# GRU recurrence ahead of attention: first input sums gate by gate, an early sigmoid table, W_k's split in halves, moved bias work and a moved wait

## Chip, cores and metric

One core of a Trainium2 chip runs the whole program in one launch. The time is device microseconds of that core, the median of several executions; lower is better.

## What is computed

The reference is a small network of four parts. The change touches the first one, a GRU over 256 time steps for 4 sequences of width 256, and the preparation of the attention that follows.

```
def cell(h, x):
    gi = x @ W_ih + b_ih
    gh = h @ W_hh + b_hh
    i_r, i_z, i_n = split(gi, 3);  h_r, h_z, h_n = split(gh, 3)
    r = sigmoid(i_r + h_r);  z = sigmoid(i_z + h_z)
    n = tanh(i_n + r * h_n)
    return (1 - z) * n + z * h
hs = scan(cell, cond_2048, x)                  # 256 steps, one after the other
x = x + causal_attention(hs, 16 heads of 128)  # q, k, v, out projections, bias bo
x = x + ffn(adaln_attention(x, cond_2048))     # 16 experts, top 4, and a shared one
```

## The kernel before

All four parts are blocks that follow one another: `gru_block`, `attention_block`, `adaln_block`, `ffn_block`. Matrices are used as two fp16 parts, a rounded one ("one" or "hi") and the rest that is left of it ("two" or "lo"); a product takes three of the four part products. The rounded part is made by ScalarE (ACT) with a Copy with a scale, or by GpSimd (POOL) with a scaling; the rest is made by VectorE (DVE) in `rest` (L414, one scalar_tensor_tensor recorded at L415) or by POOL in two instructions: a scaling into `wk_big` (L551) and a subtraction (L555).

**Loads.** SyncE (SP) issues all of them in one queue from L188 on: W_hh, x0 (the first 16 time steps of x), W_ih, cond, the bias rows, all of x, W_q, bk, W_k, and the weights of later blocks.

**Input sums.** The input part of the gates, x @ W_ih + b, is put into PSUM for 16 steps at a time (`inputs`, L223): 44 matmuls of 64 columns for the gate halves g = 0, 1 (r), 2, 3 (z), 4, 5 (n) and 6, 7 (the hidden bias of n). For the first 16 steps TensorE (PE) does them all at once before step 0 and waits for four things in `inputs_ready` (L238): a constant, the rest of x0, the bias rows, and the rest of all W_ih. For later blocks they are spread over the steps.

**A step** (written out per engine; t counts steps, k = t % 16). PE adds h @ W_hh for r, z and n (L247). ACT takes the sigmoid r (L352). DVE sums the two parts of z (z_sum, L469), then makes r * h_n + i_n with a scan (t_scan, L473). ACT takes the sigmoid z_gate (L355) and the tanh (L358). DVE multiplies z with h and -1 (the product, L476), makes the new state in fp16 with a scan (hq, L479), once more in fp32 (H, L481), and the fp16 part that is left of it (L484). PE's next step starts with hq. POOL copies the new state into `gp` (L543), which later projections read, and signals `h_stored`. DVE waits for `h_stored` of the step before at its step's end (L487), ahead of its key part (L492), so that the copy is done before the buffer of the state is written again.

**Beside the steps** each engine has other work in a fixed order. ACT: after its tanh, copies of x (t < 4), of W_k (t = 1 to 16, L395, which waits at t = 1 for W_k's load), of W_q (t = 4 to 19, L398), and from t = 16 on key and query readouts. DVE: ahead of z_sum, rests of x, of W_q (t = 5 to 20) and of the last 8 heads of W_k (t = 21 to 28), and `bk_scaled` at t = 15 (L467). POOL: after its copy, at even t from 2 to 16, the scaling and the subtraction for one of the first 8 heads of W_k; from t = 18 on a cast and a subtraction of the query (L574, L576); at even t from 40 to 58 the first attention weights; at t = 60 and 62 the output bias bo (L517 to L536): two memsets, two scalings of one row, then a scaling and a subtraction.

The only ACT table loads of the block are the one at the start and one ahead of the first sigmoid.

Of the kernel before, what the change touches and what calls it, by code (L numbers as in the profile page):

```python
# [12 lines left out]
P = 128  # L13
# [21 lines left out]
FIRST = 40  # L35
KSET = 8
# [39 lines left out]
def gru_block(nc, dram, wq, wq_part, gp, q_part, x1, adaln, attn, k_made, k_kept, k_out, load_ahead):  # L76
# [18 lines left out]
    with ExitStack() as ctx:  # L95
# [44 lines left out]
        bias_zero, inputs_ready = sem("bias_zero"), sem("inputs_ready")  # L140
        bias_one = sem("bias_one")
        x_one, x_ready = sem("x_one"), sem("x_ready")
        inputs_one, w_one_ready, w_ready = sem("inputs_one"), sem("w_one_ready"), sem("w_ready")
        wq_one, wq_ready, q_hi, q_split = sem("wq_one"), sem("wq_ready"), sem("q_hi"), sem("q_split")
        cleared = sem("cleared")
# [65 lines left out]
        def _(pe):  # L211
# [11 lines left out]
            def inputs(blk, n):  # L223

                g, k = places[n]
                if k == 0:
                    pe.matmul(sums_of(blk, g), bias[:, g * P:(g + 1) * P],
                              const[:].rearrange("p (b t) -> p b t", b=B), start=(g in (0, 2, 4)),
                              stop=False, skip_group_check=True)
                    return  # L230
                j, (w, x) = (k - 1) // 3, ((1, 0), (0, 0), (0, 1))[(k - 1) % 3]
# [3 lines left out]
                          start=False, stop=False, skip_group_check=True)  # L235
# [100 lines left out]
        def _(act):  # L336
            act.wait_ge(loaded["x0"], 16)
# [4 lines left out]
            nc.scalar.activation(flat(wih_part[:, 0]), flat(wih[:]), ACT.Copy,  # L342
                                 scale=WS).then_inc(inputs_one, 1)
# [3 lines left out]
            for t in range(T):  # L347
# [54 lines left out]
        def _(dve):  # L402
            nc.vector.memset(const[:], HS).then_inc(inputs_ready, 1)
# [10 lines left out]
            def rest(out, raw, scale, one):  # L414
# [5 lines left out]
                 x0_part[:, 0].rearrange("p j b t -> p (j b t)")).then_inc(inputs_ready, 1)  # L420
# [15 lines left out]
            dve.wait_ge(inputs_one, 2)  # L436
            rest(flat(wih_part[:, 1]), flat(wih[:]), WS, flat(wih_part[:, 0])).then_inc(inputs_ready, 1)
            dve.wait_ge(w_one_ready, 1)
            rest(flat(w_two[:]), flat(whh[:]), WS, flat(w_one[:])).then_inc(w_ready, 1)
            for t in range(T):  # L440
                bp, k, cur = t // QB % 2, t % QB, t % 2
                nxt = 1 - cur
                if B <= t - 1 < B + H1:
                    c = t - 1 - B
                    dve.wait_ge(wq_one, c + 1)
# [19 lines left out]
                if t == QB - 1:  # L465
# [12 lines left out]
                dve.wait_ge(h_in, 2 * t + 2)  # L478
                nc.vector.tensor_tensor_scan(hq[:, nxt, 0, :], times, add, 0.0,  # L479
# [6 lines left out]
                if t:  # L486
                    dve.wait_ge(h_stored, t)  # L487
# [10 lines left out]
        def _(pool):  # L498
# [18 lines left out]
            def bo_first_part():  # L517
                bo_part = attn["bo_part"]
                pool.wait_ge(attn["const_in"], 64)
                nc.gpsimd.memset(attn["ones"][:], OS).then_inc(bo_made, 1)  # L520
                nc.gpsimd.memset(bo_part[:], 0.0).then_inc(bo_made, 1)
                for n, row in enumerate((0, 32)):
                    pool.wait_ge(bo_made, 2 + n)
# [16 lines left out]
            for t in range(T):  # L540
# [24 lines left out]
                if t == FIRST + 20:  # L565
                    bo_first_part()
# [1467 lines left out]
```

## Time and profile before

| | |
|---|---|
| median of 3 runs | 1024.78 us (1024.45 to 1024.91) |
| the profiled execution | 1024.19 us, its span 1022.4 us |
| PE busy | 943.9 us (92%) |
| DVE busy | 693.8 us (68%) |
| ACT busy | 596.4 us (58%) |
| POOL busy | 570.7 us (56%) |
| mean granted TensorE clock | 0.767 |

Span is the time from the first to the last instruction; the rest of an execution's own time lies around it. A granted clock of 1.00 is TensorE at 2.4 GHz, 0.50 at 1.2 GHz. PE is the matmuls, PEld the weight loads beside them. Times in rows are microseconds from the start of the span. Spans on POOL are rough.

### The profile page before, as it was taken

How to read it: one execution, taken by the hardware profiler on the slowest of the kernel's cores; microseconds unless marked ns; L12 is line 12 of the kernel's file. 1: busy time of each engine (PE TensorE's matmuls, PEld its weight loads, DVE VectorE, ACT ScalarE, POOL GpSimd, SP SyncE). 2: the span in 40 equal slices, each digit the busy share in tenths (PEclk: the TensorE clock that was granted, in tenths of full speed). 3: DMA queues.
4: the chain of work that ended last, by engine and by line, in shares of the span. 5: the costliest groups of instructions: out<-in, count | busy, mean ns of one | idle time of the engine just before them, and what ended most of it. 6: DMA issues, size and time to landing. Idle time of an engine off the chain costs nothing. (4 is left out here: it accounts for less than half of the span.)

```text
span 1022.4 us, 37630 instructions
## 1 busy us (share of the span) xinstructions
PE 943.9 (92%) x14984; PEld 757.0 (74%) x14984; DVE 693.8 (68%) x2749; ACT 596.4 (58%) x2047; POOL 570.7 (56%) x1251
## 2 busy tenths in 40 slices
PE   3899999999999999998999999767898999999997
PEld 3789999999999999986888888635455565656564
DVE  4887777777777777774767667757773666656665
ACT  4666666666666666665777777647874423232332
POOL 1466766666666666665777766268002455556552
PEclk9555555555555555557999999979999999999999
DMA  8101111111111110113222231010000143334431
GB/s 364 44 14 24 24 24 21 22 20 24 24 24 25 24 24 16 22 24 100 71 72 71 72 134 51 2 40 1 2 2 1 47 122 119 124 108 125 119 118 42
DMA packets 79801, 58.97 MB, mean 58 GB/s; under 512 B 64886, under 2 KB 70776, under 8 KB 79116
## 3 DMA queue, kind: packets, MB, share of 16 engines
q1 hardware_dynamic: 79628, 56.58, 19.5%
q8 instruction: 119, 1.95, 0.8%
q14 instruction: 54, 0.44, 0.2%
HBM read 47.33 MB, written 8.98 MB: 55 GB/s over the span
## 5 line engine op out<-in xcount | busy, mean ns | idle before, releaser
L543 POOL COPY gp<-hq 128x16 f16<-128x16 f16 x256 | 67.5, 264 | 158.8 <-DVE hq L484 158.7
L576 POOL TENSOR_TENSOR q_part<-q_raw,q_part 128x64 f16<-128x64 f32 x238 | 113.5, 477 | 19.3
L319 PE MATMUL gq<-gp,wq_part 128*128 128x64 f16 x1428 | 121.0, 242 | 0.0
L247 PE MATMUL gr<-hq,w_one 128*128 128x4 f16 x2048 | 118.1, 166 | 0.2 <-DVE hq L484 0.2
L1924 POOL TENSOR_SCALAR w_hi<-wf_ffn 128x512 f16<-128x512 f32 (+1 forms) x56 | 29.6, 529 | 157.2 <-POOLq L1158 69.9
L303 PE MATMUL gq<-gp,raws 128*128 128x64 f16 x1440 | 115.3, 237 | 0.0
L1850 ACT ACTIVATE h_hi<-hT 128x512 f16<-128x512 f32 x56 | 35.2, 629 | 129.7 <-DVE hT L1902 129.7
L574 POOL CAST q_part<-q_raw 128x64 f16<-128x64 f32 x238 | 110.1, 463 | 0.5
L352 ACT ACTIVATE r_scan<-gr 128x8 f32<-128x8 f32 x256 | 46.1, 180 | 106.4 <-PE gr L247 106.0
L319 PEld LDWEIGHTS gq<-gp,wq_part 128*128 128x128 f16 x1428 | 94.8, 132 | 0.0
L247 PEld LDWEIGHTS gr<-hq,w_one 128*128 128x128 f16 x2048 | 94.1, 104 | 0.4 <-DVE hq L484 0.4
L469 DVE TENSOR_REDUCE z_sum<-gz 128x8 f32<-128x16 f32 x256 | 44.7, 175 | 72.9 <-PE gz L247 72.7
L1086 POOL TENSOR_SCALAR probs<-probs,rinv 128x128 f32<-128x128 f32 (+1 forms) x128 | 52.8, 425 | 66.8 <-DVE rinv L1002 66.8
L1768 PE MATMUL fb<-y_hi,w_hi 128*128 128x512 f16 x224 | 84.9, 379 | 0.1
L1768 PE MATMUL fb<-y_lo,w_hi 128*128 128x512 f16 x224 | 84.9, 379 | 0.0
L1768 PE MATMUL fb<-y_hi,w_lo 128*128 128x512 f16 x224 | 84.9, 379 | 0.0
L303 PEld LDWEIGHTS gq<-gp,raws 128*128 128x128 f16 x1440 | 82.7, 122 | 0.0
L247 PE MATMUL gr<-hq,w_two 128*128 128x4 f16 x1024 | 68.9, 172 | 12.7 <-DVE hq L479 10.5
L247 PEld LDWEIGHTS gr<-hq,w_two 128*128 128x128 f16 x1024 | 47.5, 107 | 43.3 <-DVE hq L479 30.2
L355 ACT ACTIVATE z_gate<-z_sum 128x8 f32<-128x8 f32 x256 | 53.4, 209 | 39.2 <-DVE z_sum L469 4.6
L918 ACT ACTIVATE probs<-k_made,least 128x128 f32<-128x128 f32 (+1 forms) x128 | 57.2, 447 | 31.9 <-DVE least L994 31.9
L375 ACT ACTIVATE q_raw<-gq,shared 128x64 f32<-128x64 f32 x238 | 74.5, 313 | 0.1
(260 smaller groups left out, 2958.3 us busy)
## 6 DMA issues: line engine op xcount, KB each, us to landing
wf_ffn<-in_wf SPq DMA_DIRECT2D x28, 384.0 KB, 3.2
k_kept<-k_made SPq DMA_DIRECT2D x60, 128.0 KB, 2.8
kh<-k_kept SPq DMA_DIRECT2D x16, 480.0 KB, 3.6
raw_attn<-in_pairs SPq DMA_DIRECT2D x8, 770.0 KB, 4.5
cw_of<-cw_rows SPq DMA_DIRECT2D x9, 512.0 KB, 3.8
shared<-in_wq SPq DMA_DIRECT2D x1, 2056.0 KB, 11.3
q_part<-in_wk SPq DMA_DIRECT2D x1, 2048.0 KB, 15.3
cw_of<-cw_rows SPq DMA_DIRECT2D x4, 448.0 KB, 3.9
```

The source lines that it names most:

```text
L247: mm = pe.matmul(out, w[:, j, rows], src, start=False, stop=False, skip_group_check=True)
L303: mm = pe.matmul(q_bank[1 - t % 2][:, B * QB:2 * B * QB] .rearrange("p (b t) -> p b t", b=B), wk_part[:, w, k, j * P:(j + 1) * P], gp[:, g ...
L319: mm = pe.matmul(q_bank[t % 2][:, 0:B * QB].rearrange("p (b t) -> p b t", b=B), wq_part[:, w, c, j * P:(j + 1) * P], gp[:, g, j, :, h * QB ...
L352: nc.scalar.activation(r_scan[:, 2::3], R[bp][:, k * 8:(k + 1) * 8], ACT.Sigmoid, scale=1.0 / GS).then_inc(t_in, 1)
L355: nc.scalar.activation(z_gate[:], z_sum[:], ACT.Sigmoid, scale=1.0 / GS).then_inc(z_ready, 1)
L375: nc.scalar.activation(q_raw[:, m % 2, :], q_bank[t % 2][:, 0:B * QB], ACT.Identity, bias=wq[:, c, J * P:J * P + 1], scale=1.0 / GS).then_ ...
L543: nc.gpsimd.tensor_copy(gp[:, :, :, :, t].rearrange("p q j b -> p q (j b)"), hq[:, nxt, :, 2::3]).then_inc(h_stored, 1)
L574: nc.gpsimd.tensor_copy(q_part[:, 0, h, :, :, c], src).then_inc(q_hi, 1)
L576: nc.gpsimd.tensor_tensor(q_part[:, 1, h, :, :, c], src, q_part[:, 0, h, :, :, c], ALU.subtract).then_inc(q_split, 1)
L918: a = nc.scalar.activation(probs[:, u % 2, c], logits[:, u % 2, c], ACT.Exp, bias=least[:, u % 2, tc:tc + 1], scale=-1.0, accum_out=rsum[: ...
L1086: a = nc.gpsimd.tensor_scalar(probs[:, u % 2, c], probs[:, u % 2, c], rinv[:, u % 2, tc:tc + 1], 0.0, ALU.mult, ALU.add)
L1768: mm = pe.matmul(dst[:], w[:, c % 2, cols], y[:, j, halves[hf]], start=(n == 0), stop=(n == 3 * J - 1))
```

## The change

Six edits in `gru_block`. The order of the first input sums becomes all of r, then z, then n, with the bias sums last, and PE waits gate by gate; W_ih is cast and split in three parts of 512 elements. A sigmoid of one column runs on ACT ahead of everything, on a cleared z_sum. POOL's subtraction for W_k is split in two halves of 128 elements, one in an even step and one in the odd one behind it. The last 5 heads of W_q's rounded part go from ACT (t = 15 to 19) to POOL (odd t from 7 to 15). The splits of bo go from POOL to DVE (t = 60, 62, 64), their memsets to t = 38 on POOL, and `bk_scaled` goes from t = 15 to t = 5. DVE's wait for `h_stored` goes from the end of a step to ahead of the hq scan, one step later.

```diff
+WQ_ACT = 11
...
-                if k == 0:
+                if k == 6:
                     pe.matmul(sums_of(blk, g), bias[:, g * P:(g + 1) * P],
...
-            places = [(g, k) for g in range(8) for k in range(7 if g < 6 else 1)]
-            pe.wait_ge(inputs_ready, 4)
-            for n in range(len(places)):
+            places = [(g, k) for g in range(6) for k in range(6)] + [(g, 6) for g in range(8)]
+            firsts = [(g, 0) for g in (0, 2, 4)]
+            pe.wait_ge(wih_ready, 1)
+            for n, (g, k) in enumerate(places):
+                if k == 0 and g % 2 == 0:
+                    pe.wait_ge(wih_ready, g // 2 + 2)
+                if (g, k) == (0, 6):
+                    pe.wait_ge(bias_ready, 2)
                 inputs(0, n)
...
         def _(act):
+            act.wait_ge(bias_one, 1)
+            nc.scalar.activation(z_gate[:, 0:1], z_sum[:, 0:1], ACT.Sigmoid)
             act.wait_ge(loaded["x0"], 16)
...
             act.wait_ge(loaded["wih"], 16)
-            nc.scalar.activation(flat(wih_part[:, 0]), flat(wih[:]), ACT.Copy,
-                                 scale=WS).then_inc(inputs_one, 1)
+            for g in range(3):
+                cols = slice(g * D, (g + 1) * D)
+                nc.scalar.activation(wih_part[:, 0, :, cols], wih[:, :, cols], ACT.Copy,
+                                     scale=WS).then_inc(inputs_one, 1)
...
-                        act.wait_ge(inputs_ready, 4)
+                        act.wait_ge(wih_ready, 4)
...
-                if B <= t < B + H1:
+                if B <= t < B + WQ_ACT:
                     nc.scalar.activation(wq_part[:, 0, t - B], wq[:, t - B, 0:J * P], ACT.Copy,
                                          scale=WS).then_inc(wq_one, 1)
...
-            dve.wait_ge(loaded["bias"], 32)
-            dve.wait_ge(bias_zero, 2)
-            for row in (0, 32):
-                nc.vector.tensor_scalar(bias[row:row + 2, :], bias_raw[row:row + 2, :], WS, None,
-                                        ALU.mult).then_inc(bias_one, 1)
-            dve.wait_ge(bias_one, 2)
-            rest(bias[32:34, :], bias_raw[32:34, :], WS, bias[32:34, :]).then_inc(inputs_ready, 1)
             dve.wait_ge(loaded["cond"], 16)
...
-            dve.wait_ge(inputs_one, 2)
-            rest(flat(wih_part[:, 1]), flat(wih[:]), WS, flat(wih_part[:, 0])).then_inc(inputs_ready, 1)
+            for g in range(3):
+                cols = slice(g * D, (g + 1) * D)
+                dve.wait_ge(inputs_one, 2 + g)
+                rest(wih_part[:, 1, :, cols], wih[:, :, cols], WS, wih_part[:, 0, :, cols]).then_inc(wih_ready, 1)
+                if g == 0:
+                    dve.wait_ge(loaded["bias"], 32)
+                    dve.wait_ge(bias_zero, 2)
+                    for row in (0, 32):
+                        nc.vector.tensor_scalar(bias[row:row + 2, :], bias_raw[row:row + 2, :], WS, None,
+                                                ALU.mult).then_inc(bias_one, 1)
+            dve.wait_ge(bias_one, 3)
+            rest(bias[32:34, :], bias_raw[32:34, :], WS, bias[32:34, :]).then_inc(bias_ready, 1)
...
-                    dve.wait_ge(wq_one, c + 1)
+                    dve.wait_ge(*((wq_one, c + 1) if c < WQ_ACT else (wq_late, c + 1 - WQ_ACT)))
...
+                if t == FIRST + 20:
+                    dve.wait_ge(attn["const_in"], 64)
+                    dve.wait_ge(bo_made, 2)
+                if t in (FIRST + 20, FIRST + 22):
+                    row = 16 * (t - FIRST - 20)
+                    nc.vector.tensor_scalar(attn["bo_part"][row:row + 1, :], attn["bo"][row:row + 1, :], OS, None,
+                                            ALU.mult).then_inc(bo_made, 1)
+                if t == FIRST + 24:
+                    dve.wait_ge(bo_made, 4)
+                    row = attn["bo_part"][32:33, :]
+                    rest(row, attn["bo"][32:33, :], OS, row).then_inc(attn["bo_ready"], 1)
...
-                if t == QB - 1:
+                if t == B + 1:
                     dve.wait_ge(loaded["wk"], 32)
                     nc.vector.tensor_scalar(bk_scaled[:], bk[:], KS * HS, None, ALU.mult).then_inc(bk_ready, 1)
...
                 dve.wait_ge(h_in, 2 * t + 2)
+                if t >= 2:
+                    dve.wait_ge(h_stored, t - 1)
                 nc.vector.tensor_tensor_scan(hq[:, nxt, 0, :], times, add, 0.0,
                                              ALU.mult, ALU.add).then_inc(h_one, 1)
...
-                if t:
-                    dve.wait_ge(h_stored, t)
                 if t >= QB:
...
-            def bo_first_part():
...
-            def bo_second_part():
...
-                if t % 2 == 0 and 2 <= t < 2 + H1:
-                    h = t // 2 - 1
...
-                    nc.gpsimd.tensor_tensor(wk_part[:, 1, h], wk_big[:], wk_part[:, 0, h],
-                                            ALU.subtract).then_inc(wk_ready, 1)
+                if 2 <= t < 2 + H1:
+
+                    h, half = t // 2 - 1, slice(t % 2 * P, (t % 2 + 1) * P)
+                    if t % 2 == 0:
...
+                    a = nc.gpsimd.tensor_tensor(wk_part[:, 1, h, half], wk_big[:, half], wk_part[:, 0, h, half],
+                                                ALU.subtract)
+                    if t % 2:
+                        a.then_inc(wk_ready, 1)
+                        c = WQ_ACT + h - 2
+                        if 0 <= h - 2 and c < H1:
+                            if h == 2:
+                                pool.wait_ge(loaded["wq"], 16)
+                            nc.gpsimd.tensor_scalar(wq_part[:, 0, c], wq[:, c, 0:J * P], WS, 0.0,
+                                                    ALU.mult, ALU.add).then_inc(wq_late, 1)
...
-                if t in (FIRST + 20, FIRST + 22):
-                    pool.wait_ge(h_stored, t + 1)
-                if t == FIRST + 20:
-                    bo_first_part()
-                if t == FIRST + 22:
-                    bo_second_part()
+                if t == FIRST - 2:
+                    nc.gpsimd.memset(attn["ones"][:], OS).then_inc(bo_made, 1)
+                    nc.gpsimd.memset(attn["bo_part"][:], 0.0).then_inc(bo_made, 1)
```

## Rows read from the trace of the kernel before

**Rows 1.** Busy time of each engine in a steady stretch, last the granted clock and DMA.
```profile
200.00:300.00 100.00, 100.00 (x2505) 93.57 (x2503) 72.33 (x412) 65.63 (x294) 62.23 (x176) 0.50 0.14 23
```
**Rows 2.** Timeline of DVE in a steady step (start, length), and its hq scans.
```profile
301.08 0.21 DVE L479 TENSOR_TENSOR_SCAN hq<-new_scan 128x24 f16<-128x24 f32 x1
301.42 0.17 DVE L484 TENSOR_TENSOR hq<-H,hq 128x8 f16<-128x8 f32 x1
301.51 0.28 DVE L492 SCALAR_TENSOR_TENSOR k_made<-gq,bk_scaled,k_made 128x64 f16<-128x64 f32 x1
...
302.54 0.18 DVE L476 TENSOR_TENSOR new_scan<-z_gate,H 128x16 f32<-128x16 f32 x1
302.79 0.21 DVE L479 TENSOR_TENSOR_SCAN hq<-new_scan 128x24 f16<-128x24 f32 x1
...
L479 DVE TENSOR_TENSOR_SCAN hq<-new_scan x256: 206/208/570, 19.9 to 461.5; 128x24 f16<-128x24 f32 x128
```
**Rows 3.** Timeline of the start, up to the hq scan of step 2.
```profile
12.44 1.75 DVE L415 SCALAR_TENSOR_TENSOR w_two<-raws,w_one 128x1536 f16<-128x1536 f32 x1
17.21 0.29 PE L247 MATMUL gr<-hq,w_two 128*128 128x4 f16 x4
17.89 1.28 ACT L352 ACT_TABLE_LOAD   x1 [7.95 <-PE gr L247]
19.19 0.18 ACT L352 ACTIVATE r_scan<-gr 128x8 f32<-128x8 f32 x1
19.89 0.21 DVE L479 TENSOR_TENSOR_SCAN hq<-new_scan 128x24 f16<-128x24 f32 x1 [0.21 <-ACT new_scan L358]
23.43 0.21 DVE L479 TENSOR_TENSOR_SCAN hq<-new_scan 128x24 f16<-128x24 f32 x1
```
**Rows 4.** W_k: its issue, its time to landing (last number), and ACT's copies.
```profile
4.64 0.45 SPq L198 DMA_DIRECT2D q_part<-in_wk  x1
...
q_part<-in_wk SPq DMA_DIRECT2D x1, 2048.0 KB, 15.3
...
21.97 0.40 ACT L395 ACTIVATE raws<-q_part 128x256 f16<-128x256 f32 x1
...
28.94 0.40 ACT L395 ACTIVATE raws<-q_part 128x256 f16<-128x256 f32 x1
29.25 0.40 ACT L398 ACTIVATE wq_part<-shared 128x256 f16<-128x256 f32 x1
```
**Rows 5.** Timelines of POOL and of DVE where they meet.
```profile
24.87 0.41 POOL L551 TENSOR_SCALAR wk_big<-q_part 128x256 f32<-128x256 f32 x1
...
25.02 0.28 DVE L476 TENSOR_TENSOR new_scan<-z_gate,H 128x16 f32<-128x16 f32 x1 [0.16 <-ACT z_gate L355]
...
28.88 0.67 POOL L555 TENSOR_TENSOR raws<-wk_big,raws 128x256 f16<-128x256 f32 x1
...
29.07 0.54 DVE L479 TENSOR_TENSOR_SCAN hq<-new_scan 128x24 f16<-128x24 f32 x1
...
95.82 0.47 POOL L576 TENSOR_TENSOR q_part<-q_raw,q_part 128x64 f16<-128x64 f32 x1
...
95.88 0.33 DVE L476 TENSOR_TENSOR new_scan<-z_gate,H 128x16 f32<-128x16 f32 x1
...
300.62 0.48 POOL L576 TENSOR_TENSOR q_part<-q_raw,q_part 128x64 f16<-128x64 f32 x1
```
**Rows 6.** Timeline of DVE in step 15.
```profile
47.63 0.65 DVE L467 TENSOR_SCALAR bk_scaled<-bk 128x16 f32<-128x16 f32 x1
48.20 0.16 DVE L469 TENSOR_REDUCE z_sum<-gz 128x8 f32<-128x16 f32 x1
```
**Rows 7.** Timeline of DVE, steps 59 to 64.
```profile
125.73 0.21 DVE L479 TENSOR_TENSOR_SCAN hq<-new_scan 128x24 f16<-128x24 f32 x1
...
135.53 0.21 DVE L479 TENSOR_TENSOR_SCAN hq<-new_scan 128x24 f16<-128x24 f32 x1
```
**Rows 8.** The waits that became instructions of their own at L491.
```profile
L491 DVEq EVENT_SEMAPHORE  x240: 21/21/21, 51.1 to 461.9; - x120
```

More of the change, by code:

```diff
@@ L225, in inputs @@
                 g, k = places[n]
-                if k == 0:
+                first = (g, k) in firsts
+                if k == 6:
                     pe.matmul(sums_of(blk, g), bias[:, g * P:(g + 1) * P],
-                              const[:].rearrange("p (b t) -> p b t", b=B), start=(g in (0, 2, 4)),
+                              const[:].rearrange("p (b t) -> p b t", b=B), start=first,
                               stop=False, skip_group_check=True)
                     return
-                j, (w, x) = (k - 1) // 3, ((1, 0), (0, 0), (0, 1))[(k - 1) % 3]
+                j, (w, x) = k // 3, ((1, 0), (0, 0), (0, 1))[k % 3]
                 src = x0_part[:, x, j] if blk == 0 else \
@@ L234, in inputs @@
                 pe.matmul(sums_of(blk, g), wih_part[:, w, j, g * P:(g + 1) * P], src,
-                          start=False, stop=False, skip_group_check=True)
-            places = [(g, k) for g in range(8) for k in range(7 if g < 6 else 1)]
-            pe.wait_ge(inputs_ready, 4)
-            for n in range(len(places)):
+                          start=first, stop=False, skip_group_check=True)
+            places = [(g, k) for g in range(6) for k in range(6)] + [(g, 6) for g in range(8)]
[6 more added lines that the diff above has]
+                    pe.wait_ge(bias_ready, 2)
                 inputs(0, n)
@@ L402, in _ @@
         def _(dve):
-            nc.vector.memset(const[:], HS).then_inc(inputs_ready, 1)
+            nc.vector.memset(z_sum[:], 0.0).then_inc(bias_one, 1)
+            nc.vector.memset(const[:], HS).then_inc(bias_ready, 1)
             nc.vector.memset(r_scan[:], 0.0).then_inc(cleared, 1)
@@ L515, in first_weights @@
                                             attn["w_first"][:, n, 0, half], ALU.subtract).then_inc(first_written, 1)
-            def bo_first_part():
[L518 to L523, printed above, removed]
-                    nc.gpsimd.tensor_scalar(bo_part[row:row + 1, :], attn["bo"][row:row + 1, :], OS, 0.0,
-                                            ALU.mult, ALU.add).then_inc(bo_made, 1)
-                pool.wait_ge(bo_made, 4)
-            def bo_second_part():
-                bo_part = attn["bo_part"]
-                pool.wait_ge(first_written, 10)
-                nc.gpsimd.tensor_scalar(wk_big[32:33, :], attn["bo"][32:33, :], OS, 0.0,
-                                        ALU.mult, ALU.add).then_inc(bo_made, 1)
-                pool.wait_ge(bo_made, 5)
-                nc.gpsimd.tensor_tensor(bo_part[32:33, :], wk_big[32:33, :], bo_part[32:33, :],
-                                        ALU.subtract).then_inc(attn["bo_ready"], 1)
-                pool.wait_ge(attn["bo_ready"], 1)
             nc.gpsimd.memset(bias_raw[:], 0.0).then_inc(bias_zero, 1)
@@ L544, in _ @@
                                       hq[:, nxt, :, 2::3]).then_inc(h_stored, 1)
[L545 to L556 removed]
+                if 2 <= t < 2 + H1:
+                    h, half = t // 2 - 1, slice(t % 2 * P, (t % 2 + 1) * P)
+                    if t % 2 == 0:
+                        if h == 0:
+                            pool.wait_ge(loaded["wk"], 32)
+                        else:
+                            pool.wait_ge(wk_ready, h)
+                        nc.gpsimd.tensor_scalar(wk_big[:], wk[:, h], KS, 0.0, ALU.mult, ALU.add) \
+                            .then_inc(wk_written, 1)
+                        pool.wait_ge(wk_one, h + 1)
+                        pool.wait_ge(wk_written, h + 1)
+                    a = nc.gpsimd.tensor_tensor(wk_part[:, 1, h, half], wk_big[:, half], wk_part[:, 0, h, half],
[8 more added lines that the diff above has]
+                                                    ALU.mult, ALU.add).then_inc(wq_late, 1)
                 if t == FIRST:
```

15 lines of the change are left out of this document (4 added, 11 removed).

## The prediction

> **What bounds the kernel now.** I read the views in the order in which they narrow the question: the stretches by time, the timeline of one even step, the timeline of the start, the DMA issues, and then the steps that took longer than the rest. The first trap is TensorE: in 200 to 300 us it is recorded as busy all the time at a granted clock of 0.50, that is at 1.2 GHz [rows 1]. It does not bound the steps. The step runs through four engines in turn, and its length is the distance of two hq scans: 302.79 - 301.08 = 1.707 us [rows 2]. 254 distances (steps 2 to 255) make the recurrence. It ends with the last hq scan at 461.5 [rows 2], and what follows waits for it. So whatever is saved on that chain, or before its first link, comes off the total, and nothing else of the edit does.
>
> Where is the chain longer than 1.707? In the first twenty steps, where hq scans are stretched or start late [rows 5, 6], and from step 59 (125.73) to step 64 (135.53), where it is 9.80 instead of 8.54: 1.26 us too much [rows 7]. The long steady part has nothing to gain.
>
> **Start.** Before, TensorE waits for the rest of all W_ih, the last thing DVE does ahead of W_hh's rest (w_two, 12.44 to 14.19). Then come 44 sums, and step 0 starts at 17.21; ACT loads a table at 17.89, and the first sigmoid runs at 19.19, 1.30 later [rows 3]. After, the sums of a gate need a third of W_ih, and those of r and z run while DVE works on. DVE's total work ahead of w_two is the same, so w_two is ready near 14.2 as before, and by then the sums are nearly through: step 0 starts 17.21 - 14.2 = 3.0 us earlier. The dummy pulls the sigmoid's load to where the block's first one stood, at the very start, which takes up to 1.3 off step 0's sigmoid. Together some 4.2 us.
>
> I do not book those 4.2. What is late next is W_k. ACT, in step 1, waits for it before the first W_k copy, and r of step 2 is queued behind. The transfer is issued at 4.64 and takes 15.3 us: it lands at 19.94 [rows 4]. Before, that copy ran at 21.97, so the wait was free. Moved up by 4.2 it would stand at 17.8, so it stops ACT. From the rows: the copy starts at about 19.98 (a few hundredths for the release), ACT's next instruction starts 0.31 after it (28.94 to 29.25) [rows 4], so r of step 2 is at 20.29; from a sigmoid r that finds its other inputs ready to the hq scan is 19.89 - 19.19 = 0.70 [rows 3]. Scan of step 2: 20.99 instead of 23.43, **2.44 saved**. The order of the DMA queue is untouched, so the landing should stay. Bounds: 0 if the landing came as much later, 4.2 if it did not bind. The 2 us of slack mean that errors in my start-up times, the table load among them, cost nothing.
>
> **W_k's split.** POOL's subtraction over 256 elements starts at 28.88; the hq scan, 0.21 long when clean, starts at 29.07 and takes 0.54 [rows 5]. It got its turn at 29.40, which is 0.52 after POOL's start, and lost 0.33. The same happens in steps 7, 9, 11, 13 and 17 (0.33 to 0.36 each), and once to the subtraction of step 3. With 64 elements the turn comes sooner: POOL at 95.82, the product at 95.88 takes 0.33 instead of 0.18, so its turn came at 96.03, 0.21 after the start [rows 5]. Half a head is 128 elements; on the line between, 0.31. That hits the scan by 0.12 instead of 0.33. Over five steps 5 x 0.21 = 1.07 (the last one had lost more); on steps 3 and 4 I take 0.08, because the second half, behind the copy of step 3, will touch the next product. Bounds for a half: 0.21 (as 64 elements, no hit) and 0.52 (as a whole head, nothing won).
>
> In odd steps the second half starts behind the copy into gp, about 1.04 after a scan, and its turn ends by 1.35; the next product of z stands at 1.45. No hit, with 0.10 to spare. But in steps 7 to 15 a W_q scaling follows it on POOL. It cannot start before that product is through, so it starts some 0.07 before the next hq scan. A POOL scaling over 256 elements lets go 0.25 after its start (24.87, and the product at 25.02 takes 0.28 instead of 0.18) [rows 5]. Cost 0.19 each, five times: **-0.95**. So the halving is nearly paid back by the W_q heads that POOL takes over.
>
> **bk_scaled and ACT's five copies.** In step 15 bk_scaled starts at 47.63, takes 0.65 because POOL holds the port, and z_sum comes at 48.20 [rows 6]. Without it z_sum stands at 47.63, and everything after it moves with it: 0.57. The W_q rest that waits for ACT stays. In step 5 the same scaling now meets POOL's wk_big and makes z_sum about 0.26 late, but there the late scan is no longer hit: 0 net, bounds -0.3 and +0.2. The W_q copies of ACT in steps 15 to 19 made DVE's rest late: they are worth 0.18, 0.11 and 0.04 in steps 16, 19 and 20, together 0.33.
>
> **Bias of the output.** POOL's bo work in steps 60 to 62 costs 1.26 up to step 64 [rows 7]. After, DVE does two scalings over one row and one rest, after its key part (301.51 + 0.28 = 301.79), with only z_sum and t_scan, of about 0.2 each, still to come before the product at 302.54 [rows 2]; each fits, but pushes POOL's cast back by up to 0.2, and the 64-element subtraction normally lets go just before the product. I charge 0.1 each for two steps, and 0.1 for the memsets in step 38. 1.26 - 0.3 = **0.96**, bounds 0.5 and 1.26.
>
> **The moved wait.** The hq scan now has two waits. Where two are written, the one written last becomes an instruction of its own ahead (240 of 21 ns at L491, which is the second of its pair), and the first stays on the instruction [rows 8]. Here the last is h_stored, two steps old and long met. From one instruction through such a wait to the next is 301.42 to 301.51, 0.09, and the scan has 302.79 - 302.54 = 0.25 after the product [rows 2]: 0. The key part has one wait less, and is not on the path: 0.
>
> **Sum:** 2.44 + 0.08 + 1.07 - 0.95 + 0.57 + 0.33 + 0.96 = 4.50. The profiled execution took 1024.19, so 1019.7; the median of the runs is 0.6 above it, so on that scale 1024.8 - 4.5 = **1020.3 us**.
>
> **A rule against the change.** The rows say that POOL lets the port go before its recorded end: the 64-element subtraction at 300.62 lasts 0.48, and the product at 302.54 - 1.71 = 300.83, inside it, takes its usual 0.18 in every steady step [rows 2, 5]. The Trainium skill (SBUF — State Buffer, Who interferes with whom) says that a DVE instruction with two SBUF inputs and a GpSimd instruction that reads SBUF exclude each other, and that the loser is blocked until the other's whole instruction is over. The exclusion agrees with the trace, the whole length does not.
>
> **Rivals.** (1) The port is held for the whole of the half subtraction. Between 0.48 for 64 and 0.67 for 256 elements [rows 5] a half lasts about 0.54. It then blocks the scan by 0.35, as much as now, and in odd steps the product by 0.13, eight times: 1.07 + 0.08 of gain go and 1.0 is lost, total gain 2.4, 1022.4. By the skill's rule this is what would happen. The unstretched product of every steady step speaks against: chance 0.13. (2) W_k's landing does not bind, as when ACT's wait is met sooner than I read: gain 4.5 - 2.44 + 4.2 = 6.3, 1018.5. Against it is the DMA row; chance 0.08. (3) The slower one: at L479 the instruction put ahead waits for h_in, and the scan stands behind it. Then each step pays the 21 ns and the dispatch, some 0.055 by the pair above, and 254 x 0.055 = 14 us make 1020.3 + 14 = 1034. From 18 ns a step on the gain is gone, from 26 on it is slower by over 0.2%. All pairs that I found have the other order: 0.07. (4) The change does not do what it says: a second table load stays at step 0. It costs 1.3 of the 2 us of slack, 0 in all; it is part of the forecast. The forecast itself has 0.62; the last 0.10 are collisions of POOL and DVE at other places, and the clock changes after the recurrence, within 0.2% either way.
>
> **Numbers.** From the bounds, a gain of 2.6 to 6.8 takes in most of rivals 1 and 2: 1018.0 to 1022.2. 0.2% is 2.05 us, about what a measurement can tell. Faster: 0.62 + 0.08 + half of rival 1 + 0.04 = 0.80; slower 0.08; same 0.12.
>
> **What would show it.** A first step near 14 instead of 17.2, no table load there, and an idle ACT before the first W_k copy at 19.98; r of step 2 near 20.3. Half subtractions beside hq scans of 0.33 instead of 0.54; scans of 0.4 in steps 8 to 16; step 15 near 2.2 us; steps 60 to 64 near 8.8 in all. Wrong would be a steady distance other than 1.707, a copy of W_k before 19.9, or a last hq scan later than 458.

## The result, and the profile after

| | before | after |
|---|---|---|
| median of 5 runs | 1024.45 us (1020.25 to 1024.91) | 1018.48 us (1016.18 to 1020.58) |
| the profiled execution | 1024.19, span 1022.4 | 1020.58, span 1018.8 |
| last hq scan | 461.52 | 457.18 |
| from it to the end of the span | 560.9 | 561.6 |

The ratio of after to before is 0.9953, with an interval of 0.9933 to 0.9972: 4.8 us faster by the ratio (2.9 to 6.9), 6.0 by the medians. Forecast were 1020.3 and a gain of 4.50 up to the last hq scan; that scan came 461.52 - 457.18 = 4.34 earlier. What follows it, called the tail below, took 560.9 and 561.6 in these two executions, and between 556.5 and 563.0 over the fourteen kernels profiled here, none of which edits that part. That spread is larger than the whole change, so below the parts are read from distances of hq scans, and times only where several rounds were run.

The steady part, in the same three views as [rows 1, 2]: the busy time of a stretch, DVE in a steady step, and the summary of the hq scans.

```profile
200.00:300.00 100.00, 100.00 (x2515) 93.69 (x2512) 72.28 (x410) 65.31 (x293) 62.74 (x177) 0.50 0.15 24
...
300.17 0.21 DVE L510 TENSOR_TENSOR_SCAN hq<-new_scan 128x24 f16<-128x24 f32 x1
...
301.88 0.21 DVE L510 TENSOR_TENSOR_SCAN hq<-new_scan 128x24 f16<-128x24 f32 x1
...
L510 DVE TENSOR_TENSOR_SCAN hq<-new_scan x256: 206/208/453, 15.6 to 457.2; 128x24 f16<-128x24 f32 x128
```

301.88 - 300.17 = 1.71: the step is what it was, and TensorE is still at 1.2 GHz. The longest scan is now 453 ns instead of 570. The start, which answers to [rows 3, 4]: its timeline, then the time of W_k's transfer.

```profile
0.73 1.28 ACT L348 ACT_TABLE_LOAD   x1 [0.73 <-PEq L2040]
2.03 0.20 ACT L348 ACTIVATE z_gate<-z_sum 128x1 f32<-128x1 f32 x1
4.62 0.45 SPq L201 DMA_DIRECT2D q_part<-in_wk  x1
12.32 1.76 DVE L430 SCALAR_TENSOR_TENSOR w_two<-raws,w_one 128x1536 f16<-128x1536 f32 x1
14.83 0.18 ACT L366 ACTIVATE r_scan<-gr 128x8 f32<-128x8 f32 x1 [4.75 <-PE gr L257]
20.11 0.42 ACT L409 ACTIVATE raws<-q_part 128x256 f16<-128x256 f32 x1 [2.36 <-DMA q_part<-in_wk]
20.43 0.16 ACT L366 ACTIVATE r_scan<-gr 128x8 f32<-128x8 f32 x1
21.11 0.21 DVE L510 TENSOR_TENSOR_SCAN hq<-new_scan 128x24 f16<-128x24 f32 x1 [0.21 <-ACT new_scan L372]
...
q_part<-in_wk SPq DMA_DIRECT2D x1, 2048.0 KB, 15.5
```

The first sigmoid runs at 14.83 instead of 19.19. Then ACT stands idle for 2.36 at the first W_k copy, until the transfer has landed (4.62 + 15.5 = 20.1), and of the 4.36 won, 2.32 are left at the hq scan of step 2 (23.43 to 21.11).

Where the rest went is a table. Each column is the time between the hq scans of two steps, in us; the first is the start of that of step 2, the last that of step 255. It has the kernels of the experiments too; 40-59 is left out.

| kernel | step 2 | 2-4 | 4-14 | 14-15 | 15-20 | 20-28 | 28-40 | 59-64 | 64-255 | last |
|---|---|---|---|---|---|---|---|---|---|---|
| before | 23.43 | 3.93 | 18.76 | 2.73 | 9.48 | 13.90 | 20.49 | 9.80 | 325.99 | 461.52 |
| after | 21.11 | 3.67 | 18.24 | 1.91 | 9.18 | 14.22 | 20.64 | 9.23 | 325.99 | 457.18 |
| wk_first | 19.31 | 3.67 | 18.23 | 1.91 | 9.18 | 13.90 | 20.66 | 9.21 | 326.06 | 455.18 |
| no_dummy | 21.18 | 3.67 | 18.24 | 1.90 | 9.19 | 14.23 | 20.65 | 9.23 | 326.02 | 457.38 |
| first_plain | 20.32 | 3.66 | 18.26 | 1.91 | 9.20 | 13.91 | 20.65 | 9.25 | 326.03 | 456.27 |
| wait_swapped | 21.20 | 3.87 | 18.88 | 1.90 | 9.53 | 14.94 | 21.39 | 9.55 | 339.88 | 474.98 |
| whole_heads | 21.15 | 3.91 | 18.86 | 1.91 | 9.67 | 14.41 | 20.67 | 9.23 | 326.03 | 458.84 |
| wq_on_act | 21.02 | 3.67 | 17.67 | 1.92 | 9.55 | 14.25 | 20.65 | 9.23 | 326.05 | 457.05 |
| wait_back | 20.83 | 3.73 | 17.97 | 1.92 | 8.95 | 14.08 | 20.65 | 9.21 | 326.01 | 456.35 |
| four_waits | 20.84 | 3.70 | 18.18 | 1.90 | 8.94 | 14.55 | 20.63 | 9.22 | 328.11 | 459.08 |
| twelve_waits | 21.07 | 3.70 | 18.11 | 1.91 | 8.95 | 14.22 | 20.84 | 9.22 | 326.02 | 457.26 |
| bo_ahead | 21.08 | 3.66 | 18.24 | 1.90 | 9.20 | 14.25 | 20.64 | 8.65 | 326.25 | 456.90 |
| side_work | 19.84 | 3.69 | 17.99 | 1.92 | 8.75 | 13.69 | 20.49 | 8.65 | 326.18 | 454.26 |
| all_side | 19.26 | 3.66 | 17.85 | 1.71 | 8.96 | 13.68 | 20.50 | 8.64 | 326.16 | 453.50 |

Clean, 4-14 would be 10 x 1.707 = 17.07. What it takes beyond that comes from meetings of DVE and POOL, in which one of the two holds the other up; they are shown here for steps 7 to 9, first DVE, then POOL.

```profile
30.17 0.29 DVE L510 TENSOR_TENSOR_SCAN hq<-new_scan 128x24 f16<-128x24 f32 x1
30.78 0.43 DVE L430 SCALAR_TENSOR_TENSOR wq_part<-shared,wq_part 128x256 f16<-128x256 f32 x1
31.70 0.34 DVE L505 TENSOR_TENSOR new_scan<-z_gate,H 128x16 f32<-128x16 f32 x1
33.78 0.45 DVE L510 TENSOR_TENSOR_SCAN hq<-new_scan 128x24 f16<-128x24 f32 x1
...
29.94 0.45 POOL L565 TENSOR_TENSOR raws<-wk_big,raws 128x128 f16<-128x128 f32 x1
30.82 0.49 POOL L551 COPY gp<-hq 128x16 f16<-128x16 f16 x1 [0.43 <-DVE hq L515]
31.61 0.40 POOL L573 TENSOR_SCALAR wq_part<-shared 128x256 f16<-128x256 f32 x1
33.74 0.43 POOL L565 TENSOR_TENSOR raws<-wk_big,raws 128x128 f16<-128x128 f32 x1
```

A half subtraction begun 0.23 ahead of the scan stretches it from 0.21 to 0.29, one begun 0.04 ahead to 0.45. DVE's turn is the moment from which it would have taken its usual time. The scan's turn comes 30.17 + 0.29 - 0.21 - 29.94 = 0.31 after POOL's start in the one, 33.78 + 0.45 - 0.21 - 33.74 = 0.28 in the other. The W_q scaling, begun 0.09 ahead of the product, stretches that from 0.18 to 0.34: its turn comes 31.70 + 0.34 - 0.18 - 31.61 = 0.25 after.

DVE in step 15, answering to [rows 6]; then three places that cost something new: step 20 (from DVE), step 27 and step 62 (POOL and DVE).

```profile
43.93 0.42 DVE L430 SCALAR_TENSOR_TENSOR wq_part<-shared,wq_part 128x256 f16<-128x256 f32 x1 [0.39 <-ACT wq_part L412]
44.27 0.17 DVE L498 TENSOR_REDUCE z_sum<-gz 128x8 f32<-128x16 f32 x1
...
53.66 0.18 DVE L505 TENSOR_TENSOR new_scan<-z_gate,H 128x16 f32<-128x16 f32 x1 [0.27 <-ACT z_gate L369]
54.11 0.21 DVE L510 TENSOR_TENSOR_SCAN hq<-new_scan 128x24 f16<-128x24 f32 x1 [0.27 <-DVE new_scan L505]
...
66.03 0.47 POOL L591 TENSOR_TENSOR q_part<-q_raw,q_part 128x64 f16<-128x64 f32 x1
66.04 0.39 DVE L505 TENSOR_TENSOR new_scan<-z_gate,H 128x16 f32<-128x16 f32 x1
...
126.21 0.46 POOL L589 CAST q_part<-q_raw 128x64 f16<-128x64 f32 x1
126.23 0.58 DVE L478 TENSOR_SCALAR bo_part_attn<-bo_attn 1x256 f16<-1x256 f32 x1
126.85 0.17 DVE L498 TENSOR_REDUCE z_sum<-gz 128x8 f32<-128x16 f32 x1
```

In step 15 nothing stands between the rest and z_sum any more. In step 20 the scan starts 54.11 - 53.66 - 0.18 = 0.27 behind the product's end, where 0.04 is usual, and nothing in the rows explains it; four_waits below does.

### The profile page after: what moved, and what is told of

It reads as the page before. It is cut to its first block and busy times, and to the rows that moved or that the text cites. A ratio compares the mean times of both kernels' runs of the same rounds, so it can differ in the third digit from the quotient of the medians.

```text
span 1018.8 us, 37639 instructions
## 1 busy us (share of the span) xinstructions
PE 945.0 (93%) x14984; PEld 756.8 (74%) x14984; DVE 693.8 (68%) x2755; ACT 594.2 (58%) x2044; POOL 572.8 (56%) x1260
## 6 DMA issues: line engine op xcount, KB each, us to landing
q_part<-in_wk SPq DMA_DIRECT2D x1, 2048.0 KB, 15.5
```

## Experiments

Each diff is against the changed kernel unless it says otherwise. A kernel that was run once is read by its hq scans alone.

**wk_first**: does W_k's landing bind? W_k's load goes ahead of W_q's.

```diff
+            sp.dma_start(wq, dram["wq"]).then_inc(loaded["wq"], 16)      # behind W_k's load
-            sp.dma_start(wq, dram["wq"]).then_inc(loaded["wq"], 16)      # ahead of it
```

> The changed kernel with bk and W_k issued ahead of W_q; nothing else. If W_k's landing is what holds step 2, W_k lands near 15 us and ACT no longer stands still: the hq scan of step 2 comes at 17.35 + 1.76 = 19.1 instead of 21.11, and the last one at 455.2 instead of 457.18; the whole is 2.0 us shorter than the changed kernel. W_q, needed in step 4 at about 22.8, lands near 20 and costs nothing. If something else holds step 2 (the clock, the copies of x), the scan stays at 21.1.

The timeline of ACT and of DVE, and the transfer:

```profile
17.90 0.40 ACT L409 ACTIVATE raws<-q_part 128x256 f16<-128x256 f32 x1
18.50 0.18 ACT L366 ACTIVATE r_scan<-gr 128x8 f32<-128x8 f32 x1 [0.20 <-PE gr L257]
...
19.31 0.21 DVE L510 TENSOR_TENSOR_SCAN hq<-new_scan 128x24 f16<-128x24 f32 x1
...
q_part<-in_wk SPq DMA_DIRECT2D x1, 2048.0 KB, 10.9
```

No idle time stands before the copy any more, and r of step 2 waits for TensorE. Step 2 comes 1.80 earlier, though the first sigmoid ran 0.26 later in this execution (15.09 for 14.83). The last scan comes 2.00 earlier, the number that was expected, but 0.32 of it arise in 20-28 (see below). Over 5 rounds: 1017.61 us, ratio to before 0.9950 (0.9927 to 0.9974). That is not apart from the changed kernel's ratio: 2 us are within what the tail moves. So the landing bound step 2, shown by the scans; that the total follows is not resolved.

**no_dummy** and **first_plain** take the early sigmoid out, the one from the changed kernel, the other from wk_first.

```diff
-            act.wait_ge(bias_one, 1)
-            nc.scalar.activation(z_gate[:, 0:1], z_sum[:, 0:1], ACT.Sigmoid)
```

> The changed kernel without the early sigmoid, so that the table is loaded ahead of step 0's sigmoid. If the load is absorbed by the wait for W_k, the first sigmoid comes 1.3 us later (16.1 instead of 14.83), and the hq scan of step 2 stays at 21.1. If the early load is worth something in this kernel, that scan comes up to 1.3 later, at 22.4.

> W_k ahead of W_q and no early sigmoid: the table is loaded ahead of step 0's sigmoid. If the load is worth 1.3 us as soon as W_k's landing no longer binds, the hq scan of step 2 comes at 19.31 + 1.3 = 20.6, where with the load but without this order it was at 21.18 and with the early load it made no difference. If it is worth nothing, 19.3.

ACT and DVE of no_dummy, then of first_plain:

```profile
14.96 1.28 ACT L364 ACT_TABLE_LOAD   x1 [4.72 <-PE gr L257]
16.26 0.18 ACT L364 ACTIVATE r_scan<-gr 128x8 f32<-128x8 f32 x1
20.18 0.42 ACT L407 ACTIVATE raws<-q_part 128x256 f16<-128x256 f32 x1 [1.03 <-DMA q_part<-in_wk]
...
21.18 0.21 DVE L508 TENSOR_TENSOR_SCAN hq<-new_scan 128x24 f16<-128x24 f32 x1 [0.21 <-ACT new_scan L370]
```

```profile
14.82 1.28 ACT L364 ACT_TABLE_LOAD   x1 [4.73 <-PE gr L257]
16.12 0.18 ACT L364 ACTIVATE r_scan<-gr 128x8 f32<-128x8 f32 x1
...
20.32 0.21 DVE L508 TENSOR_TENSOR_SCAN hq<-new_scan 128x24 f16<-128x24 f32 x1
```

In no_dummy the first sigmoid is 1.43 late and step 2 only 0.07: the idle time before the copy shrinks from 2.36 to 1.03 instead. In this change the early table is worth nothing. Behind an early W_k the scans of step 2 differ by 20.32 - 19.31 = 1.01. Of the load's own price, 16.12 - 14.82 = 1.30 on an ACT that had been idle for 4.73, the 0.26 by which wk_first itself started later is missing there. The Trainium skill (ScalarE: Activation LUTs, What ACT_TABLE_LOAD costs) gives 2.66 for a switch to another set of functions, 1.28 for the load and 1.38 for a drain; the 1.28 of the load agree, the drain's part does not show here.

**wait_swapped** writes the two waits ahead of the hq scan the other way round: rival 3, made on purpose.

```diff
-                dve.wait_ge(h_in, 2 * t + 2)
                 if t >= 2:
                     dve.wait_ge(h_stored, t - 1)
+                dve.wait_ge(h_in, 2 * t + 2)
```

> The changed kernel with the two waits of the hq scan written in the other order, h_stored first. If the wait written last becomes the instruction ahead, that one now waits for h_in and the scan is dispatched behind it: tanh to hq scan goes from 250 ns to about 305 in each step, the steady distance from 1.707 to 1.76, 254 x 0.055 = 14 us more, a total near 1033. If the order does not matter, the distance stays 1.707.

DVE in a steady step, and the separate waits in this kernel (254, as in the changed one):

```profile
302.05 0.18 DVE L505 TENSOR_TENSOR new_scan<-z_gate,H 128x16 f32<-128x16 f32 x1
302.37 0.21 DVE L510 TENSOR_TENSOR_SCAN hq<-new_scan 128x24 f16<-128x24 f32 x1
...
L509 DVEq EVENT_SEMAPHORE  x254: 21/21/21, 21.1 to 474.9; - x127
```

The scan starts 0.32 behind the product's start instead of 0.25; from the tanh's start to the scan's it is 319 ns instead of 250 (medians from step 70 on). That is 69 ns, where 55 had been booked. The last scan came at 474.98, 17.8 later than in the changed kernel: 254 x 0.069 = 17.5. Over 3 rounds 1037.61 us, ratio 1.0152 (1.0122 to 1.0183). So the order of two lines decides between a gain of 5 and a loss of 15 us, and the rule read from [rows 8] holds.

**wait_back** puts the wait for `h_stored` back to the step's end.

```diff
-                if t >= 2:
-                    dve.wait_ge(h_stored, t - 1)
...
+                if t:
+                    dve.wait_ge(h_stored, t)
                 if t >= QB:
```

> The changed kernel with the wait for h_stored put back to the end of the step, ahead of the key part. If the move is worth nothing, as I predicted, steady steps stay at 1.707 and the last hq scan stays within 0.4 us of 457.18 (steps 27 and 28, which lost 0.17 each by a meeting of a few ns, may fall either way). If DVE's side work gained from it, scans before step 28 come up to 1 us later.

DVE, then POOL, in steps 7 and 8, which answer to the rows of the changed kernel above:

```profile
30.67 0.46 DVE L430 SCALAR_TENSOR_TENSOR wq_part<-shared,wq_part 128x256 f16<-128x256 f32 x1
31.53 0.29 DVE L505 TENSOR_TENSOR new_scan<-z_gate,H 128x16 f32<-128x16 f32 x1
...
30.66 0.26 POOL L551 COPY gp<-hq 128x16 f16<-128x16 f16 x1 [0.43 <-DVE hq L513]
31.39 0.40 POOL L573 TENSOR_SCALAR wq_part<-shared 128x256 f16<-128x256 f32 x1
```

With the wait at the step's end, DVE's next W_q rest starts just behind POOL's copy (30.66, 30.67), and the copy takes 0.26. With the wait moved, the rest is under way first (30.78, copy at 30.82) and the copy takes 0.49. Counted from the scan before, POOL's half subtractions and its scaling into `wk_big` are then some 0.2 later, its W_q scaling 0.04. So the scaling starts nearer to the product and the next half subtraction nearer to the scan: 0.34 for the product of step 8 against 0.29 here, and 0.45 for the scan of step 9 against 0.29. The table has the price: 0.27 in 4-14, 0.23 in 15-20 (all of it in step 20), 0.14 in 20-28. From step 2 to the last scan it is 436.07 against 435.52, 0.55 (at most 0.4 had been expected). Its one time, 1021.11, says nothing, its tail being the longest of all (563.0).

**whole_heads** subtracts a whole head in the even steps again.

```diff
-                    a = nc.gpsimd.tensor_tensor(wk_part[:, 1, h, half], wk_big[:, half], wk_part[:, 0, h, half],
-                                                ALU.subtract)
+                    if t % 2 == 0:
+                        nc.gpsimd.tensor_tensor(wk_part[:, 1, h], wk_big[:], wk_part[:, 0, h],
+                                                ALU.subtract).then_inc(wk_ready, 1)
                     if t % 2:
-                        a.then_inc(wk_ready, 1)
```

> The changed kernel with W_k's subtraction over whole heads again, in even steps; the W_q scalings stay on POOL in odd steps. If the halving works by letting go of the port sooner, hq scans of odd steps are stretched to 0.54 again (0.33 each); the W_q scaling now starts right behind the copy, lets go before the product and hits nothing: steps 4 to 14 take 17.07 + 0.27 + 4 x 0.33 = 18.7 instead of 18.24. If the port were held for the whole instruction either way, both kernels would lose the same and 18.24 would stay.

POOL and DVE in step 7:

```profile
30.46 0.69 POOL L566 TENSOR_TENSOR raws<-wk_big,raws 128x256 f16<-128x256 f32 x1
...
30.69 0.53 DVE L510 TENSOR_TENSOR_SCAN hq<-new_scan 128x24 f16<-128x24 f32 x1
```

The scan is 0.53 again, the turn 0.55 after POOL's start. Up to step 20 the halves are worth 0.24 + 0.62 + 0.49 = 1.35. This undoes rival 1: with the same operations around it, a half keeps DVE off for 0.3, a whole head for 0.55, each less than its recorded length.

**wq_on_act** leaves all 16 W_q heads on ACT.

```diff
-WQ_ACT = 11
+WQ_ACT = 16
```

> The changed kernel with all 16 W_q copies on ACT again; the halves of W_k stay. If POOL's W_q scalings are what the halving was paid back with, steps 8, 10, 12 and 14 lose their lateness: from the hq scan of step 4 to that of step 14 it is 17.8 us instead of 18.24, while from step 14 to 20 about 0.2 come back through ACT (11.3 instead of 11.09). Net last scan 0.2 to 0.3 earlier than in the changed kernel, after allowing for W_k's landing. If the scalings do no harm, step 4 to 14 stays at 18.24 and the whole gets 0.2 later.

4-14 gains 0.57, and 15-20 loses 0.37. From step 2 to 28 the two kernels differ by 0.16, to the disadvantage of POOL: what the change gives to POOL is no gain at all. The row of the scaling that meets the product of step 8 (31.61) shows why. At the last scan 0.13 are left of it, where 0.2 to 0.3 had been expected. With one execution each that is not clear of chance: the last scans of no_dummy and of the changed kernel differ by 0.20.

**four_waits** and **twelve_waits** ask what the 0.23 of step 20 is. The scan starts 0.26 to 0.27 behind the product's end there in all seven kernels with the moved wait in this order, whose step 2 lies anywhere from 19.31 to 21.18, so it doesn't hang on the time. (In wait_swapped it is 0.48.) Waits that are long met go in at the end of step 3, or of steps 3, 5 and 7.

```diff
+                if t == 3:                   # twelve_waits: if t in (3, 5, 7)
+                    for _ in range(1):
+                        for name, count in (("x0", 16), ("wih", 16), ("cond", 16), ("bias", 32)):
+                            dve.wait_ge(loaded[name], count)
```

> The changed kernel with four more waits on DVE at the end of step 3, each long met. They leave nothing out. In all eight kernels with the moved wait, the hq scan of step 20 starts 0.26 to 0.27 behind the end of the product, where with the wait at the step's end it starts 0.04 behind; no row of DVE, ACT or POOL differs otherwise. Theory A: it is something at a fixed place of DVE's instruction stream (the stream is handed on in pieces), so four instructions more in front move it: step 20 comes back to 1.92 as in the kernel with the wait put back, and the 0.23 appears elsewhere or falls into idle time. Theory B: it belongs to step 20's own pattern (the product late, its two waits behind it): step 20 stays at 2.15. Either way the last hq scan moves by no more than 0.4 from 457.2.

> The same with four such waits at the end of each of steps 3, 5 and 7. Theory A: step 20 at 1.92 again, and if the 0.23 shows anywhere, one or two steps earlier than step 20. Theory B: step 20 at 2.15. Four waits of 21 ns each cost at most 0.1 a step where they stand, ahead of DVE's W_q rest, whose start they may push back by that much.

Step 20 took 1.91 and 1.92 instead of 2.15: theory A. In the trace, 24 and 28 separate waits precede its scan instead of 22, so fewer instructions were added than written, and they were enough. But the 0.4 that I allowed the last scan was wrong. In twelve_waits the gap shows later, in steps 34 and 50; in four_waits it shows in steps 66, 82, 98 and so on to 242, every 16th. DVE in step 66:

```profile
134.13 0.18 DVE L505 TENSOR_TENSOR new_scan<-z_gate,H 128x16 f32<-128x16 f32 x1
134.56 0.21 DVE L510 TENSOR_TENSOR_SCAN hq<-new_scan 128x24 f16<-128x24 f32 x1 [0.25 <-ACT new_scan L372]
```

Twelve such steps of 1.885 instead of 1.707 make 2.1, and 64-255 takes 328.11 instead of 325.99.

The traces say where the places are. Count DVE's recorded instructions from the first one, separate waits included. The late scan of step 20 is number 192 in every kernel that has it; the late ones are numbers 320 and 448 in twelve_waits, and 576, 704, 832 and so on to 1984 in four_waits. All are 64 more than a multiple of 128, and a steady step has 8 such instructions, so the place returns every 16 steps. It shows only where that number falls right behind a separate wait: the instruction then starts 0.42 to 0.44 behind the wait. In wait_back number 192 is the scan of step 20 as well, but no separate wait stands ahead of it, and it is on time. In side_work and all_side, described below, number 704 and every 128th behind it is the key part, which is off the chain. DVE of side_work in steps 81 and 82:

```profile
157.27 0.21 DVE L484 TENSOR_TENSOR_SCAN hq<-new_scan 128x24 f16<-128x24 f32 x1
157.69 0.28 DVE L525 SCALAR_TENSOR_TENSOR k_made<-gq,bk_scaled,k_made 128x64 f16<-128x64 f32 x1
...
158.98 0.21 DVE L484 TENSOR_TENSOR_SCAN hq<-new_scan 128x24 f16<-128x24 f32 x1
159.75 0.28 DVE L525 SCALAR_TENSOR_TENSOR k_made<-gq,bk_scaled,k_made 128x64 f16<-128x64 f32 x1 [0.26 <-issue]
```

The key part starts 0.77 behind its scan instead of 0.42, in step 82 and every 16th up to 242, and costs nothing. So DVE stops for some 0.35 at these places, of which 0.2 showed in the scans. Behind each of the late instructions, 0.65 to 0.73 after its start, the trace has a DMA packet of 8 KB of the kind "instruction". That fits a program that is handed to the engine in pieces of 128 such instructions; why the handing on stops the engine no row shows.

**bo_ahead** moves DVE's bo work from ahead of z_sum to ahead of the key part.

```diff
-                if t == FIRST + 20:          # and the blocks for t = +20, +22, +24 ahead of z_sum's wait
...
+                if t == FIRST + 20:          # the same blocks behind the state's rest
```

> The changed kernel with DVE's three bo instructions moved ahead of the key part of the same step's end, directly behind the fp16 rest of the state. If they cost because POOL's copy and cast take the port before them (step 62: issued 0.02 us behind the cast, 0.58 long instead of 0.35), they now start before the copy, end in time for z_sum, and steps 59 to 64 take 8.7 instead of 9.24. If their own length is what costs, it stays near 9.2.

59-64 falls from 9.23 to 8.65, but step 65 takes 0.22 of it. At the old place the scaling ahead of step 62's z_sum was caught by POOL's cast (126.21 and 126.23 above): it took 0.58, z_sum came at 126.85, and that step took 2.04.

**side_work** puts these together. Against the changed kernel: W_k's load first; DVE's small scalings (`bk_scaled`, `gain` and those of bo) behind the state's rest, ahead of the key part, with the wait for `h_stored` ahead of them; `gain`, which the changed kernel makes at steps 20 and 22 ahead of z_sum, ten steps later; `bk_scaled` at step 4; bo's memsets at the program's start; bo's rest in two halves. **all_side** adds W_q on ACT and DVE's W_q and W_k rests one step later.

```diff
-                if B <= t - 1 < B + H1:
-                    c = t - 1 - B
+                if B <= t - 2 < B + H1:
+                    c = t - 2 - B
```

> What the runs so far recommend, on top of the changed kernel: W_k ahead of W_q in the queue, the wait for h_stored back at the step's end, the small DVE scalings (bk_scaled, gain, bo) issued directly behind the state's rest and ahead of the key part, gain ten steps later where no head rest stands beside it, bo's rest in two halves, POOL's two memsets of bo in its idle time at the start. If side work costs only by where it meets POOL, steps 4 to 14 take 17.7 us, 18 to 28 take 17.1 instead of 18.07, 28 to 40 20.5 instead of 20.64, 59 to 64 8.6, and the last hq scan comes at 453.0, 4.2 before the changed kernel and 8.5 before the kernel before: a ratio near 0.992. If the side work costs by its own length, the last scan stays near 454.6.

> The same with W_q's copies all on ACT, as before the change, and DVE's rests of W_q and W_k one step later, so that ACT's copy is always a step ahead. If POOL's scalings are the worse place and ACT's copies cost only because DVE waited for them, steps 4 to 14 take 17.4, 14 to 18 take 7.0 instead of 7.24, and the last scan is at 452.6, 0.4 before the other one. If ACT's copies hold up r or z_gate by themselves, it is later than the other one by 0.2 or more.

| 5 rounds | median | ratio to before |
|---|---|---|
| side_work | 1016.72 us | 0.9929 (0.9915 to 0.9942) |
| all_side | 1015.99 us | 0.9921 (0.9902 to 0.9941) |

Their last hq scans stand at 454.26 and 453.50, 2.9 and 3.7 ahead of the changed kernel's, where 4.2 and 4.6 had been expected. Side_work's whole start was 0.5 to 0.6 later than that of wk_first and all_side in this execution; from step 2 on it and all_side differ by 0.18 only. The table shows where: step 2, 20-28, 28-40 and 59-64, and in all_side step 15 at a clean 1.71. side_work loses in steps 8 and 10 (1.98 each), where its scaling now meets the product from nearer; all_side has the scan of every odd step from 7 to 15 stretched to 0.38 instead. `gain` was moved along with the rest, and no run separates what its place is worth. Both beat before clearly; against the changed kernel they were not run side by side.

## Why the prediction was right, and where it was not

**Start**, right. Said was 2.44 with the scan at 20.99; it was 2.32 and 21.11. The copy began 0.13 later (20.11 for 19.98), the 0.31 from the copy to r measured 0.32, the 0.70 from r to the scan 0.68. wk_first shows that the landing binds, no_dummy that the table load lies in the slack, as rival 4 had it.

**W_k's split**, right, if small: 1.07 + 0.08 were booked, whole_heads measures 1.35. A half's turn comes 0.28 to 0.31 after its start, as the line between 64 and 256 elements gave it. Rival 1, the port held to the end of a half (0.43 to 0.45 here), is out, and so is the whole-instruction rule of the Trainium skill (SBUF — State Buffer, Who interferes with whom) as to its length; that the two engines exclude each other while it lasts agrees with every stretched row above.

**POOL's W_q scalings and ACT's five copies**: the failing step is "it starts some 0.07 before the next hq scan". It starts 0.09 before the *product* (31.61, 31.70), so it did not wait for the product to be through. The price came out near all the same: 0.57 over steps 8 to 14, 0.14 each instead of 0.19 (0.25 - 0.07 is 0.18). That is luck: another instruction was hit than the one that was priced. ACT's side was booked at 0.33 and measures 0.37.

**bk_scaled**: 0.57 booked, 14-15 fell by 0.82. The step took "z_sum stands at 47.63", that is 1.51 behind the scan; it stands at 44.27 - 43.02 = 1.25. What was overlooked is that DVE's W_q rest before it was stretched as well, to 0.61, by a POOL scaling begun 0.06 ahead; now the rest begins 0.01 ahead of that scaling and runs in 0.42. Step 5, booked at 0 net, takes 1.98 where side_work, with the scaling in step 4, has 1.70; but step 6 takes 1.71 instead of 2.04, the scan of step 5 being hit no more. That is the exchange that was booked, except that the split alone would have bought most of it: step 6 takes 1.79 in side_work, so the two steps together are 0.20 longer here.

**The moved wait** is the step that failed: "The key part has one wait less, and is not on the path: 0". The waits ahead of the scan are indeed free (325.99 before and after). But up to step 15 it is DVE's next W_q rest, not a key part, that stood behind the old wait. Let go earlier, it comes in front of POOL's copy, and that costs 0.27 in 4-14 (wait_back). Another 0.23, in step 20, is a stop of DVE's instruction stream between product and scan, which shows because the moved wait stands right ahead of the scan (four_waits, wait_back): no step of the prediction looked for such a thing. Rival 3, the other order of the two waits, was priced at 55 ns a step "by the pair above", which the rows named there don't give; wait_swapped measures 69.

**Bias of the output**: 0.96 booked with 0.1 for the memsets in it. Measured are 0.57 in 59-64 and a loss of 0.15 in 28-40: 0.42 in all, below the lower bound. The failing step is "I charge 0.1 each for two steps": it priced what DVE's scalings do to POOL. The price is what POOL does to them: steps 60, 62 and 64 took 1.82, 2.04 and 1.94, together 0.68 over three clean ones.

**Not booked**: 0.32 in 20-28. In steps 27 and 28 POOL's subtraction starts 7 and 6 ns ahead of the product and stretches it by 0.2 (66.03 and 66.04 above). In wk_first, whose steps are the same but shifted, it does not happen; in wait_back it happens once. The prediction's list of where the chain is longer than 1.707 also leaves out steps 40 to 59, 33.01 before and 32.99 after, where 19 clean steps would take 32.43. The change doesn't touch what POOL and DVE do there, and no run tried it.

The mechanism of the largest term held. That the sum came within 0.16 of the 4.34 is in part luck, because errors of 0.1 to 0.6 went both ways: the split, bk_scaled and the W_q rests gave more, the wait, bo and steps 27 and 28 gave less. The parts don't add up to the total either, since each sets where POOL stands for the next; that is the measure of how well any of them can be forecast here.

What stays open is the tail. It spread over 6.5 us among these profiles with no order by kernel, but it goes with TensorE's granted clock. Behind the last hq scan the trace has 27 us at a granted 0.50 in four_waits (tail 556.5), 30 to 36 in the nine kernels from 559.0 to 560.9, and 39 to 42 in the four from 561.4 to 563.0. The clock over 40 slices of the span, in four_waits and in wait_back, whose tail was the longest:

```profile
PEclk8555555555555555558999999979999999999999
...
PEclk8555555555555555558999999979897999999999
```

This is seen side by side only; no run was made on what lowers the clock there. Open too is what DVE does at a stop of its stream.

## What to carry to other kernels

When a start is pulled forward, look for the first load that was just hidden: it takes the rest of the gain, and moving it one place up the queue gives it back. Two engines that keep each other waiting must be planned as a pair, down to which one is a few ns ahead: a wait taken off one engine changes who comes first, and the step that pays is a later one. Where an instruction has two waits, write the one that is met last first, and look in the trace which of them became an instruction of its own; and in a long chain of steps read single steps for a gap that returns at a fixed distance. Here two more recorded instructions ahead of the steady part put it on the path, and it showed only behind a wait that had become an instruction of its own.

## What the runs showed of the hardware

- DVE's turn after a POOL operation comes well before that operation's recorded end: 0.28 to 0.31 for a subtraction over 128 elements recorded as 0.43 to 0.45, 0.55 for 256 recorded as 0.69, 0.25 for a scaling over 256 recorded as 0.40.
- It goes both ways: POOL's copy over 16 elements takes 0.49 instead of 0.26 when DVE's rest over 256 started 0.04 ahead of it.
- Of two waits ahead of an instruction the one written last becomes an instruction of its own. Where that is the late one, it costs 69 ns each time, 17.8 us in this kernel.
- DVE's instruction stream has a place every 128 recorded instructions (numbers 192, 320, 448 and on) where the next one starts 0.42 to 0.44 us behind a separate wait that stands right ahead of it: 44 times in twelve of these kernels. Where it lay against the chain was worth 0.23 us in the changed kernel, 2.1 us in four_waits and nothing in side_work.
- Behind the last hq scan, fourteen executions of 556.5 to 563.0 us line up with 27 to 42 us of TensorE at a granted clock of 0.50.
- The same transfer of 2 MB took 15.5 us behind W_q's and 10.9 ahead of it.
